# Gathered rows held still and expert weights moving in the third layer's expert tiles

## The edit

With `gated`, the expansion takes `xT` of a tile as stationary operand and 512 columns of the expert's weights as the moving one, straight from `w_up` at an address from a register. The weight copy and `w_tile` are gone there. The product has the tokens on the partitions, so the product of the gate and up halves goes to `h_rows` and is turned by two transposes, which ScalarE copies to `hT`. TensorE's order in a body is now: expand t+2, transpose the gathered rows of t+3, transpose `h_rows` of t+1, down product t. The second layer's path keeps its order. The core of the diff:

```diff
-        if not gated:
+        if gated:
+            h_rows = up_h
+        else:
             hT = [sb(f"{tag}_hT{j}", [P, F]) for j in range(2)]
-
-        w_tile = [sb(f"{tag}_w_tile{j}", [P, KT * UP]) for j in range(2)]
+            w_tile = [sb(f"{tag}_w_tile{j}", [P, KT * UP]) for j in range(2)]
...
+            def expand_rows(j, t):
+                e = expert_of(pe, t)
+
+                pe.wait_ge(q["T_out"], t + 1)
+                after(pe, q["h"], t - 1)
+                for k in range(KT):
+                    x = nc.tensor.matmul(bank[2 + j][:, :], xT[j][:, k * P:(k + 1) * P],
+                                         cols(w_up, e * (KT * UP) + k * UP, UP), start=(k == 0), stop=(k == KT - 1))
+                x.then_inc(q["up"], 1)
+
+            def turned(j, t):
+
+                pe.wait_ge(q["h"], t + 1)
+                after(pe, q["turned_out"], t - 1)
+                for k in range(FT):
+                    x = nc.tensor.transpose(bank[4 + j][:, k * P:(k + 1) * P], h_rows[j][:, k * P:(k + 1) * P],
+                                            core.ident[:, :])
+                x.then_inc(q["turned"], 1)
+
             def body(j4, t):
                 j = j4 % 2
-                e = expert_of(pe, t)
-                if has(t, S - 1):
-                    expand(1 - j, t + 1)
+                if gated:
+                    if has(t, S - 2):
+                        expand_rows(j, t + 2)
+                    e = expert_of(pe, t)
+                else:
+                    e = expert_of(pe, t)
+                    if has(t, S - 1):
+                        expand(1 - j, t + 1)
                 if has(t, S - 3):
                     transposed((j4 + 3) % 4, t + 3)
-
-                pe.wait_ge(q["h"], t + 1)
-                if not gated:
+                if gated:
+                    if has(t, S - 1):
+                        turned(1 - j, t + 1)
+
+                    pe.wait_ge(q["turned_out"], t + 1)
+                else:
+
+                    pe.wait_ge(q["h"], t + 1)
                     pe.wait_ge(q["h_act"], t + 1)
                 after(pe, q["y"], t - 1)
...
-            expand(0, 0)
-            transposed(2, 2)
+            if gated:
+                expand_rows(0, 0)
+                transposed(2, 2)
+                expand_rows(1, 1)
+                turned(0, 0)
+            else:
+                expand(0, 0)
+                transposed(2, 2)
...
+            def take_turned(j, t):
+
+                act.wait_ge(q["turned"], t + 1)
+                after(act, q["down"], t - 1)
+                nc.scalar.copy(hT[j][:, 0:F], bank[4 + j][:, 0:F]).then_inc(q["turned_out"], 1)
+
             def body(j4, t):
                 j = j4 % 2
-                if has(t, S - 2):
+                if gated:
+                    if has(t, S - 2):
+                        activate(j, t + 2)
+                elif has(t, S - 2):
                     place_weights(j, t + 2)
-                if has(t, S - 1):
+                if not gated and has(t, S - 1):
                     activate(1 - j, t + 1)
                 if has(t, S - 3):
                     take_T(1 - j, t + 3)
+                if gated and has(t, S - 1):
+                    take_turned(1 - j, t + 1)
...
+            if gated:
+                take_T(0, 0)
+                take_T(1, 1)
+                activate(0, 0)
+                take_T(0, 2)
+                activate(1, 1)
+                take_turned(0, 0)
...
@@ -3492,15 +3546,18 @@
                 if gated:
 
                     dve.wait_ge(q["silu"], t + 1)
-                    after(dve, q["down"], t - 1)
-                    nc.vector.tensor_tensor(hT[j][:, 0:F], gate_h[j][:, 0:F], bank[2 + j][:, F:2 * F], ALU.mult
+                    after(dve, q["turned"], t - 1)
+                    nc.vector.tensor_tensor(h_rows[j][:, 0:F], gate_h[j][:, 0:F], bank[2 + j][:, F:2 * F], ALU.mult
                                             ).then_inc(q["h"], 1)
...
-                if has(t, S - 1):
+                if gated:
+                    if has(t, S - 2):
+                        front(j, t + 2)
+                elif has(t, S - 1):
                     front(1 - j, t + 1)
...
             front(0, 0)
+            if gated:
+                front(1, 1)
```

More of the change, by code:

```diff
@@ L3337, in routed_experts @@
         y = xn
-        if not gated:
+        if gated:
+            h_rows = up_h
+        else:
             hT = [sb(f"{tag}_hT{j}", [P, F]) for j in range(2)]
-        w_tile = [sb(f"{tag}_w_tile{j}", [P, KT * UP]) for j in range(2)]
+            w_tile = [sb(f"{tag}_w_tile{j}", [P, KT * UP]) for j in range(2)]
         got = [sb(f"{tag}_got{j}", [P, K * D]) for j in range(4)]
         q = core.sems_in(f"{tag}q", [f"rows{j}" for j in range(4)] + [f"stored{j}" for j in range(4)] +
-                         ["w_tile", "T", "T_out", "up", "silu", "h", "h_act", "down", "y"])
+                         ["w_tile", "T", "T_out", "up", "silu", "h", "h_act", "down", "y", "turned", "turned_out"])
         block = phases.open()
@@ L3380, in products @@
         def products(j, m):
-            return (bank[2 + j] if gated else bank[2 + 2 * j + m // 4])[:, m % 4 * P:(m % 4 + 1) * P]
+            return bank[2 + 2 * j + m // 4][:, m % 4 * P:(m % 4 + 1) * P]
         def rectified(eng, ops, j, t, half, sem):
@@ L3414, in expand @@
                 after(pe, q["h"], t - 1)
-                if not gated:
-                    after(pe, q["h_act"], t - 1)
+                after(pe, q["h_act"], t - 1)
                 for m in range(UP // P):
@@ L3477, in body @@
                     take_T(1 - j, t + 3)
+                if gated and has(t, S - 1):
+                    take_turned(1 - j, t + 1)
             act.wait_ge(s["extra"], 16 * n_extra)
[L3481 to L3486, removed]
+            if gated:
[5 more added lines that the diff above has]
+                take_turned(0, 0)
+            else:
+                place_weights(0, 0)
+                take_T(0, 0)
+                take_T(1, 1)
+                place_weights(1, 1)
+                activate(0, 0)
+                take_T(0, 2)
             over_tiles(act, body, S)
```

## What the kernel has to compute

```python
topk_idx, tw = _route(x, router_w, bias)
combine = (jax.nn.one_hot(topk_idx, E, dtype=tw.dtype) * tw[..., None]).sum(1)
h = jnp.einsum('td,edf->etf', x, gate_w)      # d = 256, f = 256
u = jnp.einsum('td,edf->etf', x, up_w)
y = jnp.einsum('etf,efd->etd', jax.nn.silu(h) * u, down_w)
routed = jnp.einsum('etd,te->td', y, combine)
sh = jax.nn.silu(x @ sh_gate_w) * (x @ sh_up_w) @ sh_down_w
```

## The kernel as it stood

| | us |
|---|---|
| median of 3 runs | 1861.29 (1860.82 to 1862.26) |
| the profiled execution's own time | 1856.54 |
| its span in the trace | 1854.8 |
| PE busy in the span | 1396.5 (75%) |
| L3420 PE, third layer's expansion, x1280 | 157.7 |
| L3437 PE, third layer's down product, x320 | 82.4 |
| L3453 ACT, third layer's weight copy, x80 | 83.6 |

### Its profile

How to read it: one execution, slowest core, us unless ns; L and a number is a source line. 1 busy time by engine, 2 the same in 40 slices (tenths; PEclk the granted TensorE clock), 3 DMA queues, 4 the chain that set the end, 5 groups by cost and what they waited for, 6 DMA issues and landing times. The chain is left out here.

```text
span 1854.8 us, 32682 instructions
## 1 busy us (share of the span) xinstructions
PE 1396.5 (75%) x10652; PEld 1182.3 (64%) x10661; DVE 982.0 (53%) x2425; ACT 680.7 (37%) x1331; POOL 363.9 (20%) x451
## 2 busy tenths in 40 slices
PE   4999556677869993899999989799999862102564
PEld 3777435476769993688878869599999852101232
DVE  3777633455532223555555556522223644888886
ACT  3555421160144441233333333255555243302454
POOL 1000000001112220122222221266665300001000
PEclk9999765697869997999999997699999986555787
DMA  3000200093211102411111002022222414120001
GB/s 92 18 17 13 64 20 1 0 312 123 54 41 38 37 26 80 167 55 43 42 42 42 21 12 69 12 86 93 91 90 80 183 47 117 13 54 0 1 0 46
DMA packets 96894, 108.65 MB, mean 59 GB/s; under 512 B 27889, under 2 KB 83953, under 8 KB 96497
## 3 DMA queue, kind: packets, MB, share of 16 engines
q1 hardware_dynamic: 84240, 79.35, 14.2%
q0 software_dynamic: 9984, 27.28, 4.7%
q10 hardware_dynamic: 2592, 1.05, 0.2%
HBM read 85.55 MB, written 20.97 MB: 57 GB/s over the span
## 5 line engine op out<-in xcount | busy, mean ns | idle before, releaser
L3420 PEld LDWEIGHTS L2f_bank<-L2f_xT,L2f_w_tile 128*128 128x128 f32 x1280 | 157.3, 194 | 4.0
L3420 PE MATMUL L2f_bank<-L2f_xT,L2f_w_tile 128*128 128x128 f32 x1280 | 157.7, 277 | 0.0
L758 POOL TENSOR_TENSOR L2x_probs<-L2x_probs,L2x_inv_sum 128x512 f32<-128x512 f32 x64 | 65.2, 1040 | 286.6 <-DVE L2x_inv_sum L1025 286.6
L3496 DVE TENSOR_TENSOR L2f_hT<-L2f_gate_h,L2f_bank 128x256 f32<-128x256 f32 x80 | 33.7, 421 | 151.6 <-ACT L2f_gate_h L3466 151.6
L3453 ACT COPY L2f_w_tile<-L2f_w_up 128x1024 f32 x80 | 83.6, 1045 | 46.1 <-issue 35.6
L3420 PEld LDWEIGHTS L1f_bank<-L1f_xT,L1f_w_tile 128*128 128x128 f32 x768 | 90.8, 194 | 1.1
L3420 PE MATMUL L1f_bank<-L1f_xT,L1f_w_tile 128*128 128x128 f32 x768 | 90.9, 277 | 0.0
L3358 POOL DMA_INDIRECT L2f_y_rows<-L2f_xn,L2f_put_row x80 | 79.0, 987 | 56.1 <-DVE L2f_xn L3512 52.9
L3350 POOL DMA_INDIRECT L2f_rows<-L2f_x_rows,L2f_take_row x80 | 77.5, 969 | 49.2 <-SPq L135 23.9
L3437 PE MATMUL L1f_bank<-L1f_w_down,L1f_hT 128*128 x384 | 86.7, 379 | 0.0
L1007 DVE TENSOR_REDUCE L2x_top<-L2x_bank 128x4 f32<-128x512 f32 x64 | 43.9, 686 | 78.1 <-PE L2x_bank L827 78.1
(11 more groups left out here) (652 smaller groups left out, 3389.9 us busy)
## 6 DMA issues: line engine op xcount, KB each, us to landing
L1f_w_up<-in_L_ffn_w SPq DMA_DIRECT2D x16, 512.0 KB, 9.5
L1f_w_down<-in_L_ffn_w SPq DMA_DIRECT2D x16, 512.0 KB, 9.3
L2f_got<-L2f_y_rows SPq DMA_DIRECT2D x16, 512.0 KB, 4.1
L2f_w_up<-in_L_ffn_gate_w SPq DMA_DIRECT2D x16, 256.0 KB, 2.8
L2f_w_up<-in_L_ffn_up_w SPq DMA_DIRECT2D x16, 256.0 KB, 3.0
L2f_w_down<-in_L_ffn_down_w SPq DMA_DIRECT2D x16, 256.0 KB, 3.6
x<-in_x SPq DMA_DIRECT2D x4, 512.0 KB, 7.7
L0x_ctx<-in_ctx SPq DMA_DIRECT2D x16, 128.0 KB, 2.1
```

The costliest lines, as they stand in the source:

```text
L758: nc.gpsimd.tensor_tensor(probs[c][:, :, :], probs[c][:, :, :], inv_sum[:, c, :][:, :, None].to_broadcast([P, 4, P]), ALU.mult).then_inc(s ...
L3420: x = nc.tensor.matmul(products(j, m), w_tile[j][:, at:at + P], xT[j][:, k * P:(k + 1) * P], start=(k == 0), stop=(k == KT - 1))
L3496: nc.vector.tensor_tensor(hT[j][:, 0:F], gate_h[j][:, 0:F], bank[2 + j][:, F:2 * F], ALU.mult).then_inc(q["h"], 1)
```

## Timing with the edit

Slower: a run takes 0.77% more time than it did.

The changed kernel takes 1875.66 us (median of 8 runs, 1872.39 to 1876.74); the kernel before, run beside it, 1861.33 us (8 runs, 1856.88 to 1862.61). The ratio is 1.0077, with a 95% interval from 1.0066 to 1.0088: slower by 14.3 us (12.3 to 16.4).

A forecast was written before the change was run, and what follows sets the result against it. The prediction took TensorE's start-to-start time per tile to bound the third layer's 80 expert tiles. It added 13 us net for transposes less expansion gain and 2 us of stall: 1861.3 + 13 + 2 = 1876 us, range 1870 to 1890.

The forecast's parts named there:

- TensorE alone sets the pace there: Third layer's 80 expert tiles: TensorE busy 50.00 of 50 us at full clock, so its 2.87 us a tile counts.
- The 1.04 us weight copy on ScalarE: Third layer's expert tiles: the copy overlaps TensorE's work and ends no wait of it, so removing it gives nothing.
- The expansion was predicted to gain: Expansion in each third-layer tile: 4 records of 512 columns replace 16 of 128, 1.72 against 1.78 us, gaining 0.06 us.
- Two transposes at 0.22 us: Third layer's expert tiles: the two new transposes cost 0.22 us a tile, as the two old ones do.
- The predicted net of 0.16 us a tile: Third layer's expert tiles: transposes cost 0.22 us, the expansion gains 0.06, so each tile takes 0.16 us more.
- 13 us for the loop: Third layer's expert loop: net 0.16 us a tile times 80 tiles makes 13 us, all on the path.
- the saving at the end: Tail of the third layer's expert loop: may save under 1 us.
- a stall of about 2 us in all: Next expansion waits for the gathered tile's copy out of PSUM: 0 to 0.15 us a tile, likeliest about 2 us.
- the predicted total of 1876 us: Whole kernel: 1861.3 + 13 + 2 = 1876 us, range 1870 to 1890; chance of slower 0.89.
- The strongest way to the other side: Third layer's loop: four weight loads save 0.3 us, period 2.85 us, about 1859 us; no own chance, faster overall 0.05.

## Looking back

### Why the prediction was right

The kernel became 14.3 us slower, 1875.66 against 1861.33 us. The main cause: in a stage where TensorE has no idle time, the change adds two transposes a tile, 0.22 us of TensorE's time, and saves only 0.06 us in the expansion. Two such transposes added to the kernel before, and nothing else, cost 15.3 us (10.8 to 19.7), and a tile took 3.09 and not 2.87 us; the changed kernel without its two transposes and their copy took 1861.28 us, the time of before.

- That TensorE alone sets the pace there (busy 50.00 of 50 us at full granted clock) held: it is just as full after the change. The 1.04 us weight copy on ScalarE was predicted to be worth nothing; TensorE never idled for it before, so there was no gap to win; no run took this copy out alone.
- The expansion was predicted to gain 1.78 - 1.72 = 0.06 us, since 4 x 512 columns are as many as 16 x 128; the durations were taken from an attention stage of the same kernel with the same shapes. The trace after shows 1.72 us. With the operands exchanged and the weights passed 512 columns at a time, and nothing turned, the kernel before went to 1854.95 us, 0.9978 of its time.
- Two transposes at 0.22 us: 0.21 us in the trace after. The predicted net of 0.16 us a tile was 0.15 (period 2.87 to 3.02 us), and 13 us for the loop were 12.5: 11.4 in its 77 full periods, 2.8 more at its start, where one more expansion now runs ahead, and 1.6 less at its end. The prediction had only the saving at the end, as under 1 us.
- One step missed: a stall of about 2 us in all, because the expansion now needs a copy made just before it. The period is 3.02 us in every full body and there is no stall, so this term measured 0. The prediction read 0.38 us between the copy's end and the next expansion and took the semaphore, the address and the weight load to need nearly all of it. After the change the gap is 0.45 us; without the two new transposes 0.23 us cost nothing in two bodies of four, and I estimate 0.34 us for the tightest one, so that at least 0.1 us was to spare. The chain exists: with that copy one place later on ScalarE the time was 1896.49 us, and in the kernel without the two transposes, which give it time, two bodies in four took 2.88 to 2.90 us and not 2.80. That the predicted total of 1876 us came out nearly exact is partly luck: in place of the 2 us of stall stand 1.8 us of change outside the loop or of variation, which the interval of 12.3 to 16.4 us allows.
- The strongest way to the other side was that the short weight loads cost more than the columns say, so that four in place of 16 save 0.3 us. It did not show: 4 loads against 16 made 0.06 us. Its figures, 2.85 us a tile and 1859 us, do not follow from its own terms either: 2.87 + 0.22 - 0.30 = 2.79 us, or about 1855 us. The forecast did not rest on them.

This trace has f32 products of two records each, and from start to start a record takes 1780 / 16 = 111 ns at 128 columns and 1720 / 4 = 430 ns at 512, both at full granted clock. The Trainium skill, page "TensorE: Matmul & The Clock Gate", section "Back-to-back issue gap", gives an isolated distance between products of N / 2.4 + 2.5 ns, 216 ns at N = 512, and a sustained one of about 131 ns at 512 and 81 ns at 128. Twice the isolated formula is 112 and 432 ns, so the trace agrees with its shape, doubled for these f32 records. It does not agree with the sustained pair, by which a wide product costs 1.6 narrow ones and the expansion would have shrunk by more than half; the trace says 3.9.

The Trainium skill, page "Perfetto Trace Analysis", section "Identifying the Most-Contended Engine", says to judge TensorE by the arithmetic done against its peak and by the busy share of its weight loads, and not by the busy share of its products. Here the share of the weight loads fell from 48.25 to 31.87 us of 50 while the loop's period grew from 2.87 to 3.02 us. Taken as free time this fall misleads; the measurement decides.

### What to carry to other kernels

Before swapping stationary and moving operands, count moving columns and not instructions or weight loads: if the total of columns passed stays the same, only the small fixed part is gained, and a transpose that the new layout needs must fit into that. Take block costs from start-to-start distances of the same shapes elsewhere in the same trace. And look how long before its use each operand becomes ready under the new order, and how much of that time the way from one to the other needs; here one 0.4 us copy moved back by one place on ScalarE made the difference between no stall and 21 us.

### What was not expected

With narrow products whose moving operand has an address out of a register, TensorE came to wait for its own sequencer: the changed kernel with its weights in 128-column pieces took 1904.30 us, where the columns say 1881. Its first full bodies took 3.09 us, as the columns say, and later ones 3.25 to 3.7 us. In a later body the weight load came 0.84 us after the copy that it needs, because the sequencer came to it only then: it had still to end the read of the expert number (302 ns), register work (151 ns) and the address (46 ns). The same narrow products from fixed addresses, in the old order, had no gap (2.87 us a body). Eight address computations of 46 ns a tile instead of two are 0.28 us more for the sequencer, against 0.37 us lost in the period. That these computations are the cause, and not the 24 more loads and products to issue in this order of the program, is argued and not shown: no run changed the addresses alone, and the two narrow kernels differ also in their order and in how often TensorE reads the expert's number.
